# Earlier gathers, halved waits, moved zeroing and a bias by matmul in the first stage of a graph layer with experts

**Profiler page.** How to read it: one execution, slowest core, us unless ns; L and a number is a source line. 1 busy time by engine, 2 the same in 40 slices (tenths; PEclk the granted TensorE clock), 3 DMA queues, 4 the chain that set the end, 5 groups by cost and what they waited for, 6 DMA issues and landing times.

```text
span 1757.6 us, 43623 instructions
## 1 busy us (share of the span) xinstructions
PE 1495.2 (85%) x11580; PEld 1252.8 (71%) x11581; DVE 1087.4 (62%) x2369; ACT 694.3 (40%) x1579; POOL 516.4 (29%) x449
## 2 busy tenths in 40 slices
PE   5792774999999999999999994988999999899342
PEld 4572563787888888888888883877888888788342
DVE  7691899787787878778787863323333333333585
ACT  1351656444444444444444430323333333333237
POOL 1757330012121111212111122434444444444000
PEclk9896796999999999999999996999999999999655
DMA  8201118100000000000000003676666666755754
GB/s 256 90 24 49 64 43 281 58 13 26 12 12 24 12 24 12 24 12 12 24 12 24 12 15 100 200 250 202 217 202 212 186 184 198 218 177 190 259 188 146
DMA packets 163727, 187.47 MB, mean 107 GB/s; under 512 B 33876, under 2 KB 131959, under 8 KB 163522
## 3 DMA queue, kind: packets, MB, share of 16 engines
q1 hardware_dynamic: 143666, 149.93, 26.6%
q0 software_dynamic: 18144, 35.99, 6.7%
q10 hardware_dynamic: 1872, 1.02, 0.2%
HBM read 140.63 MB, written 51.34 MB: 109 GB/s over the span
## 4 chain that ended last, share of the span: by engine, by line
PE 71%; DVE 8%; issue 5%; ACT 3%; DMA 3%; another core or an unknown queue 3%; SPq 2%; POOL 2%; DVEq 2%; ACTq 1%; POOLq 0%
PE banks L1012 32%; PE banks L1131 12%; PE banks L1122 10%; PE banks L1000 8%; DVE work L1227 3%; PE banks L1104 2%; POOL work L561 2%; PE banks L901 1%; PE banks L1031 1%; PE banks L920 1%; ACT big L858 1%; SPq L427 1%; DMA work<-ytab 1%; DMA work<-xtab,lt 1%
## 5 line engine op out<-in xcount | busy, mean ns | idle before, releaser
L1012 PE MATMUL banks<-parts_r,counts_r 128*128 128x512 f32 x2401 | 605.8, 401 | 1.6 <-issue 1.0
L1012 PEld LDWEIGHTS banks<-parts_r,counts_r 128*128 128x128 f32 x2401 | 438.1, 189 | 90.4 <-issue 4.5
L752 ACT CAST counts_r<-banks 128x784 fp32r<-128x784 f32 x392 | 300.4, 816 | 430.7 <-PE banks L1000 414.0
L1227 DVE TENSOR_TENSOR work<-edge,iota_two 128x1024 bf16<-128x1024 bf16 (+1 forms) x784 | 434.1, 623 | 51.7 <-PE banks L1000 42.1
L595 POOL DMA_INDIRECT lists<-entry,slot x98 | 122.2, 1247 | 633.6 <-DVEq L1468 585.3
L1131 PE MATMUL banks<-big,work 128*128 x992 | 246.0, 391 | 23.1 <-ACT work L819 18.3
L1122 PE MATMUL banks<-work 128*128 128x128 f32 x1984 | 248.7, 279 | 1.9 <-issue 0.4
L1122 PEld LDWEIGHTS banks<-work 128*128 128x128 f32 x1984 | 235.7, 195 | 7.0 <-issue 6.9
L1131 PEld LDWEIGHTS banks<-big,work 128*128 128x128 f32 x992 | 179.4, 191 | 60.7 <-issue 37.7
L1000 PEld LDWEIGHTS banks<-work 128*128 128x128 bf16 x3136 | 152.6, 98 | 72.4 <-issue 67.6
L1000 PE MATMUL banks<-work 128*128 128x98 bf16 x3136 | 184.8, 210 | 17.7 <-DVE work L1227 9.2
(11 more groups left out here) (206 smaller groups left out, 1125.0 us busy)
## 6 DMA issues: line engine op xcount, KB each, us to landing
work<-in_L_gnn_w_dram SPq DMA_DIRECT2D x64, 512.0 KB
big<-in_L_gnn_w_dram SPq DMA_DIRECT2D x64, 512.0 KB
ytab<-zeros SPq DMA_DIRECT2D x1, 12416.0 KB
big<-in_L_gnn_b_dram SPq DMA_DIRECT2D x64, 128.0 KB
restab<-big SPq DMA_DIRECT2D x7, 896.0 KB, 4.1
big<-xtab SPq DMA_DIRECT2D x7, 896.0 KB
res_mem<-restab SPq DMA_DIRECT2D x24, 256.0 KB, 2.7
xtab<-pair_mem SPq DMA_DIRECT2D x24, 256.0 KB, 2.2
```

The lines of the kernel that those rows point to most:

```text
L752: nc.scalar.copy(counts[h][:, :, i * WB * WN:(i + 1) * WB * WN].rearrange("p b (h w) -> p h b w", h=2), built_ps[i % 2][:, :, 0:WB * WV // ...
L1012: last = pe.matmul(agg_ps[h], counts[h][:, b, :], parts[:, b, :], start=(b == 0), stop=(b == NB - 1))
L1227: return dve.tensor_tensor(hot, digits.rearrange("p (c t) -> p c t", t=2).unsqueeze(2).to_broadcast([P, c, n, 2]), iota_two[:, 0:n, :].uns ...
```

**Timings so far.**

| | before |
|---|---|
| time, median of 3 (lowest to highest) | 1770.37 us (1769.46 to 1774.2) |
| profiled execution: its own time; its span | 1759.4 us; 1757.6 us |
| mean granted clock of TensorE | 0.927 of full speed |
| PE busy | 1495.2 us (85%) |
| DVE busy | 1087.4 us (62%) |
| ACT busy | 694.3 us (40%) |
| POOL busy | 516.4 us (29%) |
| first multiplication of the aggregation (L1012) | at 302.75 us |

**Task.**

```python
deg_out = clip(segment_sum(ones, src), 1.0); deg_in = clip(segment_sum(ones, dst), 1.0)
h = feats * rsqrt(deg_out)[:, None]
m = segment_sum(h[src], dst) * rsqrt(deg_in)[:, None]
x = m @ W_gc + b_gc + (feats @ W_res + b_res)
logits = x @ Wg + bg                      # top 2 of 64 experts, softmax over the two
core = sum_k gate_k * (gelu(x @ w1[e_k] + b1[e_k]) @ w2[e_k] + b2[e_k])
y = x + core
y = (y - mean(y, 0)) * rsqrt(var(y, 0) + 1e-5) * gamma + beta
out = layernorm(feats + y)
```

**Patch.** The padded copy of `dst` is written ahead of the features' loads, that of `src` behind the first of them, each with a semaphore of its own; the first gathers wait for `dst` alone and no longer for the store of the lists, whose padding now lies in `edge`. The gathers of `found` and `dst_w` signal in two halves (13 and 12), and ScalarE waits for each half where it counts in it, at blocks 6 to 15 and 22 to 39 instead of 10 to 15 and 26 to 39. The bias is a two-row matmul into the product's bank, and the GpSimd additions are gone. The zeroing of `ytab` is cut into pieces that SyncE issues in the rounds, and the eight rows behind it are zeroed after the sends.

```diff
--- before.py
+++ after.py
@@ -149,11 +149,10 @@
...
         hi_w = part(0, NWT * P).bitcast(I32).rearrange("p (t c) -> p t c", t=NWT)
-        padlist = part(A2, NSLOT // P * 4).bitcast(I32).rearrange("p (r c) -> p r c", c=4)
-        A3 = A2 + NSLOT // P * 4
+        A3 = A5 + 2 * P + NWT
         PADS = EPAD - E
         padends = work[0:1, A3:A3 + 2 * PADS].bitcast(I32).rearrange("p (m c) -> p m c", m=2)
-        assert A5 + 2 * P + NWT <= A2 and A1 + 4 * P + 3 * P // 2 <= A2 and A3 + 2 * PADS <= AW and 2 * (HB1 + HB2) + EW // 2 <= OHW and NWT * P <= A2
+        assert A3 + 2 * PADS <= A2 and A1 + 4 * P + 3 * P // 2 <= A3 and 2 * (HB1 + HB2) + EW // 2 <= OHW and NWT * P <= A2
 
@@ -190,6 +189,7 @@
...
         edge = sb("edge", [P, NWIN])
+        padlist = edge[:, 0:NSLOT // P * 4].bitcast(I32).rearrange("p (r c) -> p r c", c=4)
         edge_lo = edge[:, 0:NWIN // 2].bitcast(BF16)
@@ -235,6 +235,8 @@
...
         bias_x = pair_mem[:, 2 * D:4 * D].rearrange("p (m d) -> p m d", m=2)
+        bias_r = sb("bias_r", [2, 2, D], F32R)
+        minus_r = sb("minus_r", [2, P], F32R)
 
@@ -300,7 +302,7 @@
...
 
-        src_in, feats_first, feats_in, weights_in, bases_in, pads_out = sem("src_in"), sem("feats_first"), sem("feats_in"), sem("weights_in"), sem("bases_in"), sem("pads_out")
+        src_in, feats_first, feats_in, weights_in, bases_in, pads_out = sem("src_in"), sem("feats_first"), sem("feats_in"), sem("weights_in"), sem("bases_in"), [sem("dst_out"), sem("src_out")]
         tails_set, lists_set, lists_out, y_zeroed = sem("tails_set"), sem("lists_set"), sem("lists_out"), sem("y_zeroed")
@@ -308,14 +310,14 @@
...
         f_staged, fT_summed, fT_ready = sem("f_staged"), sem("fT_summed"), sem("fT_ready")
-        bias_ready, multiplied, prod_copied, biased = sem("bias_ready"), sem("multiplied"), sem("prod_copied"), sem("biased")
+        bias_ready, multiplied, prod_copied = sem("bias_ready"), sem("multiplied"), sem("prod_copied")
         res_out = [sem("res_out0"), sem("res_out1")]
...
             sem("bases_set"), sem("bases_hot"), sem("binned"), sem("bins_copied"), sem("bins_summed"), sem("sums_copied"), sem("rows_counted"), sem("row_ready"))
-        found_in, found_counted, edge_ready = sem("found_in"), sem("found_counted"), sem("edge_ready")
-        dst_w_in, src_w_in, window_counted = sem("dst_w_in"), sem("src_w_in"), sem("window_counted")
+        found_in, found_counted, edge_ready = [sem("found_in0"), sem("found_in1")], sem("found_counted"), sem("edge_ready")
+        dst_w_in, src_w_in, window_counted = [sem("dst_w_in0"), sem("dst_w_in1")], sem("src_w_in"), sem("window_counted")
         digits_ready, digits_turned, edges_ready = sem("digits_ready"), sem("digits_turned"), sem("edges_ready")
@@ -398,7 +400,8 @@
...
 
-        B_FOUND, B_WINDOW = (10, 6), (26, 14)
+        B_FOUND, B_WINDOW = (6, 10), (22, 18)
+        HALF = NWT // 2 + 1
 
@@ -417,28 +420,25 @@
...
             sp.dma_start(src_i[0:EREST, EC:EC + 1], src[EC * P:E].rearrange("(p c) -> p c", c=1)).then_inc(src_in, 16)
+
+            def pad_ends(m, a, flat):
+                sp.dma_start(flat[0:EC * P].rearrange("(p c) -> p c", p=P), a[0:EC * P].rearrange("(p c) -> p c", p=P)).then_inc(pads_out[m], 16)
+                sp.dma_start(flat[EC * P:E].rearrange("(p c) -> p c", p=1), a[EC * P:E].rearrange("(p c) -> p c", p=1)).then_inc(pads_out[m], 16)
+                sp.dma_start(flat[E:EPAD].rearrange("(p c) -> p c", p=1), padends[:, m, :]).then_inc(pads_out[m], 16)
+
+            pad_ends(0, dst, dst_flat)
             sp.dma_start(G[:, 0:FIRST, D:2 * D], blocks(x, 0, FIRST)).then_inc(feats_first, 16)
-
-            for m, (a, flat) in enumerate(((dst, dst_flat), (src, src_flat))):
-                sp.dma_start(flat[0:EC * P].rearrange("(p c) -> p c", p=P), a[0:EC * P].rearrange("(p c) -> p c", p=P)).then_inc(pads_out, 16)
-                sp.dma_start(flat[EC * P:E].rearrange("(p c) -> p c", p=1), a[EC * P:E].rearrange("(p c) -> p c", p=1)).then_inc(pads_out, 16)
-                sp.dma_start(flat[E:EPAD].rearrange("(p c) -> p c", p=1), padends[:, m, :]).then_inc(pads_out, 16)
+            pad_ends(1, src, src_flat)
             sp.dma_start(G[:, FIRST:NB - 1, D:2 * D], blocks(x, FIRST, NB - 1 - FIRST)).then_inc(feats_in, 16)
...
             for j in range(NPC):
-                sp.wait_ge(biased, j + 1)
+                sp.wait_ge(prod_copied, (j + 1) * BLK7 + 2)
                 sp.dma_start(blocks(restab, j * BLK7, BLK7), G[:, j * BLK7:(j + 1) * BLK7, D:2 * D]).then_inc(res_out[j // LATE], 16)
...
                 sp.wait_ge(res_out[m], res_out_total(m))
-
-            sp.wait_ge(consts, 1)
-            n = N * 2 // P
-            sp.dma_start(ytab[0:n * P, :].rearrange("(p r) d -> p r d", p=P),
-                         zeros[:, :].unsqueeze(1).to_broadcast([P, n, D])).then_inc(y_zeroed, 16)
-            sp.dma_start(ytab[n * P:2 * N, :], zeros[0:2 * N - n * P, :]).then_inc(y_zeroed, 16)
 
@@ -469,10 +469,17 @@
...
                 load_res(s, s, 2)
-            with sp.Fori(0, NPAIR // 2 - 1) as i:
+            sp.wait_ge(consts, 1)
+            ROUNDS, n = NPAIR // 2 - 1, N * 2 // P
+            step = n // ROUNDS
+            rows = ytab[0:n * P, :].rearrange("(r p) d -> p r d", p=P)
+            with sp.Fori(0, ROUNDS) as i:
                 for s in range(2):
...
                     load_res(i * 2 + (s + 2), s, 2)
+                sp.dma_start(rows[:, ds(i * step, step), :], zeros[:, :].unsqueeze(1).to_broadcast([P, step, D])).then_inc(y_zeroed, 16)
+            sp.dma_start(rows[:, ROUNDS * step:n, :], zeros[:, :].unsqueeze(1).to_broadcast([P, n - ROUNDS * step, D])).then_inc(y_zeroed, 16)
+            sp.dma_start(ytab[n * P:2 * N, :], zeros[0:2 * N - n * P, :]).then_inc(y_zeroed, 16)
             store_x(NPAIR - 2, 0, 2)
@@ -546,27 +553,19 @@
...
 
-            def add_bias(j):
-
-                at = G[:, j * BLK7:(j + 1) * BLK7, D:2 * D]
-                pool.wait_ge(bias_ready, 1)
-                pool.wait_ge(prod_copied, (j + 1) * BLK7 + 2)
-                pool.tensor_tensor(at, at, bias_x[:, 0, :].unsqueeze(1).to_broadcast([P, BLK7, D]), ALU.add).then_inc(biased, 1)
-
-
-            pool.wait_ge(pads_out, 16 * 6)
-            pool.wait_ge(lists_out, 16)
+            pool.wait_ge(pads_out[0], 16 * 3)
             pool.wait_ge(row_ready, 1)
             for t in range(NWT):
-                pool.indirect_dma_start(found[:, t, :], None, dstpad, bass.IndirectOffsetOnAxis(ap=row_w[:, t:t + 1], axis=0)).then_inc(found_in, 16)
-            add_bias(0)
+                pool.indirect_dma_start(found[:, t, :], None, dstpad, bass.IndirectOffsetOnAxis(ap=row_w[:, t:t + 1], axis=0)
+                                        ).then_inc(found_in[t // HALF], 16)
             pool.wait_ge(edge_ready, 1)
-            for ends, flat, done in ((dst_w, dst_flat, dst_w_in), (src_w, src_flat, src_w_in)):
-                for t in range(NWT):
-                    pool.indirect_dma_start(ends[:, t, :], None, flat.rearrange("(n o) -> n o", o=1),
-                                            bass.IndirectOffsetOnAxis(ap=edge_w[:, t:t + 1], axis=0)).then_inc(done, 16)
-            for j in range(1, NPC):
-                add_bias(j)
+            for t in range(NWT):
+                pool.indirect_dma_start(dst_w[:, t, :], None, dst_flat.rearrange("(n o) -> n o", o=1),
+                                        bass.IndirectOffsetOnAxis(ap=edge_w[:, t:t + 1], axis=0)).then_inc(dst_w_in[t // HALF], 16)
+            pool.wait_ge(pads_out[1], 16 * 3)
+            for t in range(NWT):
+                pool.indirect_dma_start(src_w[:, t, :], None, src_flat.rearrange("(n o) -> n o", o=1),
+                                        bass.IndirectOffsetOnAxis(ap=edge_w[:, t:t + 1], axis=0)).then_inc(src_w_in, 16)
 
@@ -581,11 +580,6 @@
...
 
-            pool.wait_ge(y_zeroed, 32)
-
-            for s in range(RING):
-                pool.dma_start(ytab[2 * N + s:2 * N + s + 1, :], zeros[0:1, :]).then_inc(y_out[s], 16)
-
             def send(j, s, nb, valid):
@@ -600,6 +594,9 @@
...
             send(NPAIR, NPAIR % 2, 1, TAIL)
+            for s in range(RING):
+                pool.dma_start(ytab[2 * N + s:2 * N + s + 1, :], zeros[0:1, :]).then_inc(y_out[s], 16)
+            pool.wait_ge(y_zeroed, 16 * (NPAIR // 2 + 1))
 
@@ -687,19 +684,22 @@
...
                     feats_step(i * 2 + s, s)
-            act.wait_ge(found_in, 16 * NWT)
             first, n = B_FOUND
+            act.wait_ge(found_in[0], 16 * HALF)
             for b in range(first, first + n):
...
                 for t in share(b, first, n):
+                    if t == HALF:
+                        act.wait_ge(found_in[1], 16 * (NWT - HALF))
                     count_below(found[:, t, :], found[:, t, :], below[:, 0, t:t + 1], signs[:, 1, t:t + 1])
...
                     feats_step(i * 2 + s, s)
-            act.wait_ge(dst_w_in, 16 * NWT)
 
             def count_window(t):
```

(16 more changed lines are left out.)

**Outcome.** New time over old: 0.982, so faster.

| | before | after |
|---|---|---|
| median (lowest to highest), same chip | 1773.54 us (1756.74 to 1782.22) | 1742.15 us (1728.87 to 1765.47) |
| ratio, 95% interval | | 0.982 (0.9781 to 0.986) |
| profiled execution; its span | 1759.4; 1757.6 us | 1751.75; 1749.9 us |
| mean granted clock of TensorE | 0.927 | 0.939 |
| busy: PE, DVE, ACT, POOL | 1495.2, 1087.4, 694.3, 516.4 us | 1507.7, 1071.3, 695.5, 476.2 us |

The kernel became 1.8% faster, some 31 us. The ratios leave out executions that took over 1.5% longer than the fastest of the same kernel, so they need not equal the quotient of the medians.

What follows compares the result with a forecast made beforehand. The first stage, up to about 303 us, was taken as a lockstep of VectorE, TensorE and ScalarE that stalls when ScalarE waits for gathers. 12+5+12+14-4+4 = 43 us gave 1727 us, between 1706 and 1750.

Steps and rivals of the forecast that it cites:

- The way to lose that it named: Denser gathers starve the engines for longer than 25 us and zeroing disturbs the aggregation rounds: 1780 us; slower given 0.03.
- The wait for the rows: First stage, ScalarE's 16.3 us wait for dst rows: vanishes as gathers start near 20 us, saving about 12 us on VectorE.
- The wait for the windows: First stage, ScalarE's 14.7 us wait for dst windows: half the gathers suffice, wanted four blocks earlier; 5 us saved.
- The unnamed idle time: VectorE's idle time without named releaser, beside the src gathers: some 25 us may shrink by half, 12 us.
- The additions off GpSimd and the bias matmul: First stage: seven bias additions leave GpSimd, freeing VectorE from stalls, some 14 us; 49 bias matmuls on TensorE cost perhaps 4.
- The zeroing: Zeroing moves from the crowded end of the first stage into stretches where the DMA engines idle: 4 us gained.

**Why the prediction was right on the time, and which of its steps were not.**

The forecast was 1727 us, a gain of some 43 us, within 1706 to 1750. Measured on the first chip: 1742.15 us, 0.982 of the kernel before (0.9781 to 0.986), about 31 us; on another chip the same change gave 0.9924 (0.9882 to 0.9966). On the first chip the direction and the range held, in part by luck: on the other the gain was some 14 us (6 to 21), and the range had begun at a gain of 20. The forecast's sum had five gains and one cost; two of the gains, 16 us together, are not to be seen in the traces, and a third shrank. The way to lose that it named, gathers that starve the engines for longer, came half true: the stop beside the `src` gathers grew from some 28 to 42 us, but did not eat up the gain. The steps fared as follows.

**The main cause: what the change gains and what takes it back.** The gain is shown in two places. ScalarE's wait of 16.3 us for the `dst` rows is gone, and the one for the windows fell from 14.7 to 6.4 us, since the first gathers start at 19.6 instead of 38.9 us and half of a set is enough to go on. And the end of the stage, from the digits to the first aggregation matmul, shrank from 70.8 to 62.5 us once the bias had left GpSimd. With the bias matmul alone the kernel gained 13 us (6 to 20), with everything but the bias 31 us (18 to 44). Much of the first is taken back: TensorE is held up while the gathers of GpSimd follow each other every 1.25 us. Its matmuls then come one by one, mostly 0.7 to 2.8 us apart, and what it has done reaches the others late: one copy of ScalarE started 39.6 us behind the end of the matmul that it waited for. With the gathers kept at about 2 us by a memset between them, the kernel after took 1768.25 us instead of 1791.47 on the same chip, 23.2 us less, and TensorE did 303 matmuls from 150 to 175 us instead of 43. That is 0.9796 of the kernel before, some 37 us. A memset of four columns, which left the pitch at 1.26 us, left the hold-up as it was.

**The wait for the rows, 12 us on VectorE: the mechanism was right, the lead was not kept.** The wait vanished, yet of 19.3 us of earlier start only 7.1 us were left at the next set of gathers. GpSimd stood idle for 35.2 us between the two, as VectorE computes the windows' places only behind its 21st pair of one-hot groups, and a block now takes 3.52 instead of 3.23 us. The sum had treated an earlier input as an earlier result, without asking at which place of VectorE's order it is used. In a second trace of the same kernel not even that was left: the next set began at 111.2 us, against 104.9 before.

**The wait for the windows, 5 us: the wait shrank, its worth is open.** ScalarE's wait became 8.3 us shorter; what of it reached the end is not separated, as VectorE falls idle right behind it.

**The unnamed idle time, half of 25 us to go: this step failed.** VectorE's idle time without a named releaser was 39.6 us before and 42.8 us after. The prediction had seen that it lay beside the `src` gathers, and had hoped that VectorE would no longer idle into them. But ScalarE asks for the windows four blocks sooner and still waits 6.4 us, and VectorE falls idle all the same. The traces suggest a loop. A gather takes 0.94 us beside an idle VectorE and 1.31 us beside a busy one (pitch 1.25 and 1.61 us); at 1.25 us TensorE is held up; so VectorE stays idle, and in these two traces it ends only with the last gather. Of this loop only the link from the pitch to the hold-up was tested. In the trace of the kernel after it lasts from about 131 to 173 us, longer than before (152 to 180 us). The Trainium skill, page "SBUF — State Buffer", section "Who interferes with whom", says that a VectorE instruction with two inputs in SBUF contends with a GpSimd instruction that reads SBUF. The trace agrees: a gather, whose indices lie in SBUF, takes 1.31 us beside the one-hots against 0.94 us. Here this slowing of GpSimd goes with an undisturbed TensorE.

**The additions off GpSimd and the bias matmul, +14 and −4 us: the net was right, its parts were not.** The bias matmul alone, in the kernel before, gave 0.9928 (0.9889 to 0.9968), some 13 us, where the two terms made 10. Its trace has the aggregation 6.9 us earlier (295.8 against 302.7 us). The stall of 7.89 us beside three additions is gone and the operation of 7.12 us takes 3.49; with the additions put back it took 7.11. The same section of the Trainium skill calls the lock on the port pair that VectorE and GpSimd share exclusive. The stall agrees with that: the one-hot operation that VectorE began at 179.78 us, beside the additions, ended only 1.1 us behind the third of them. The matmul's cost was sized too low: the period of a block grew by 0.29 us, with the matmul alone too, which over some 40 blocks in the lockstep is 12 us (an estimate), not 4. TensorE set the period with VectorE, so most of the 0.38 us that its record shows is seen.

**The zeroing, 4 us: no gain is to be seen.** With the zeroing back at the end of the first stage the DMA engines were busy for 0.80 of the time from 260 to 300 us, and yet digits and aggregation lay 62.5 us apart, to a tenth as without it. That stretch waits for ScalarE and VectorE. The aggregation matmuls took 757.3 us with it there, 758.9 us with it in the rounds. The time of that kernel, 0.9869 (0.9781 to 0.9957), is too uncertain to settle 4 us.

**What stays open.** The two traces explain 15.6 us at the start of the aggregation, of which 6.7 us were lost again in the expert tiles of that execution; the medians differ by 31 us, so half of the gain or more is not located in a trace. The traces with and without the pauses between the gathers show the same: the aggregation began at 270.2 instead of 306.4 us, and 9.3 us of that were lost in the expert tiles; why is not shown. The start of the hold-up differs between executions: in four of the seven traces of kernels with early gathers it also struck at the first set, from about 40 to 58 us, and then the windows' gathers began at 110 to 114 us, later than the 104.9 before. One or two traces each do not tell how often. How the two parts share the gain stays open too: with the bias back on GpSimd the rest gave 0.9827 (0.9754 to 0.99), and these intervals are too wide to tell whether the parts add up. And what inside the chip keeps TensorE from issuing, or its results from being seen, at that pitch is not shown by any run.

**What to carry to other kernels.**

An input that comes sooner is worth what is left of it at the next thing that it releases: follow it to the instruction that uses it, and look at what that instruction's engine does before it. Before a stall without a named releaser goes into a sum, find the instruction that each engine waits for, see when it was done by its record, and look at what else runs at that time; here it was TensorE's, beside gathers at 1.25 us, and pauses put between the gathers gave 23 us. When two engines share the period of a lockstep, most of what is added to either counts, once per step: here 0.29 of 0.38 us.

**What the runs showed of the hardware that was not expected.**

Indirect DMAs issued by GpSimd every 1.25 us (512 B for each of 128 partitions) held TensorE up, mostly one matmul in 0.7 to 2.8 us, although the DMA engines were busy for only a fifth of the time; at 1.61 us beside a busy VectorE, and at about 2 us with pauses, they did not. During the hold-up TensorE's results reached the others late: a copy of ScalarE started 39.6 us behind the recorded end of its matmul; with the gathers spaced, one started 0.42 us behind the start of its matmul. Executions of the kernel after ran from 1728.87 to 1765.47 us; that this comes from the hold-up striking sooner in some of them than in others is likely, but not shown.
